# Contexts ahead of transposed scores, routing spread over the first pass, and a third diagonal block masked on VectorE

### What is the reference?

```python
def attn(x):                                   # 16 heads of 16, window of 128, causal
    h = layer_norm(x, ln1_w, ln1_b)
    q, k, v = h @ Wq + bq, h @ Wk + bk, h @ Wv + bv
    scores = einsum('blhd,bmhd->bhlm', q, k) * scale + bias   # bias masks j > i and i - j > 128
    x = x + einsum('bhlm,bmhd->blhd', softmax(scores), v) @ Wo + bo
    h2 = layer_norm(x, ln2_w, ln2_b)
    return x + gelu(h2 @ W1 + b1) @ W2 + b2
def routed(x):                                 # x: 32 x 512 x 256
    idx = argmax(position_code @ sign(tile_sigs).T, axis=-1)  # one expert for each of the 512 positions
    return (x @ W[idx].T + b[idx])
x = x + attn(layernorm(x))
x = x + routed(layernorm(x))
```

### What does the change do?

It reorders the work of the engines. On TensorE the down-projection parts go one place later among the transposed scores, the context of the first pair group comes between the halves of the fourth pair's transposed scores, and the next input's projections are spread further. On VectorE the first head's maximum goes ahead of the attention residual, and of each pair the third key block's diagonal is masked there instead of on GpSimd, with one instruction of 256 elements a partition for a block. In the first pass the route steps are spread over the row scores and the contexts, the later weights are split earlier, and the next input's transposes stand where they stand in other passes. Before the first pass the input is transposed ahead of the bias products.

```diff
 # GpSimd, masks
-                        for s, sign in ((0, 1), (1, -1)):
+                        for s, sign in ((0, 1), (1, -1))[kc == 2:]:
 # VectorE, before the first pass: nT_h and nT_l of batch 0 ahead of the bias steps
+            for k in range(KD):
+                until(dve, nT_ready, 0, k + 1)
+                nc.vector.tensor_copy(nT_h[:, k, :], input_bank[k][:, :]).then_inc(nTh_done, 1)
...
+            dve.wait_ge(setup_mm, 1)
+            link(nc.vector.tensor_tensor(qkv_bias[:, :], score_bank[0][:, 0:6], qkv_bias[:, :], ALU.add))
 # VectorE, route_starts: sums of the groups in three doubling steps instead of seven single ones
-                for e in range(NE - 1):
-                    link(nc.vector.tensor_tensor(r_start[:, e + 1:e + 2], r_start[:, e:e + 1], r_groups[:, e:e + 1],
-                                                 ALU.add))
+                for src, dst, step in ((r_start, r_groups, 1), (r_groups, r_start, 2), (r_start, r_groups, 4)):
+                    nc.vector.tensor_copy(dst[:, 0:step], src[:, 0:step])
+                    link(nc.vector.tensor_tensor(dst[:, step:NE], src[:, step:NE], src[:, 0:NE - step], ALU.add))
 # VectorE, last_masks
-                until(dve, exp_done, b, NT * (p + 1))
-                apart(dve, "DVE")
-                last = probs[:, p % 4, 12 * P:14 * P].rearrange("p (i h r) -> p i h r", h=2, r=HALF)
-                for h in range(2):
-                    done = nc.vector.copy_predicated(last[:, :, h, :], wraps[:, :].rearrange("p (i r) -> p i r", r=HALF),
-                                                     zeros[:, :].rearrange("p (i r) -> p i r", r=HALF))
-                done.then_inc(last_ready, 1)
+                for kc in (2, 3):
+                    until(dve, exp_done, b, NT * p + kc + 1)
+                    apart(dve, "DVE")
+                    same = probs[:, p % 4, 4 * P * kc:4 * P * kc + 2 * P].rearrange("p (i h r) -> p i h r", h=2, r=HALF)
+                    last = nc.vector.copy_predicated(same, both(wraps[:, :]), both(zeros[:, :]))
+                last.then_inc(last_ready, 1)
 # VectorE, iteration
                 if c is None:
                     wide_bias()
+                    later_weights()
                     output_bias()
...
+                if b is not None:
+                    head_max(b, 0)
                 if c is not None:
                     after_attention(c, 0)
                     after_attention(c, 1)
                     aggregate2(c)
                 if b is not None:
-                    for h in range(LOW_AT):
+                    for h in range(1, LOW_AT):
                         head_max(b, h)
-                if c is None:
-                    later_weights()
...
                     for h in range(LOW_AT, NH):
                         head_max(b, h)
+                        if c is None and h == LOW_AT:
+                            route_choice()
+                        if c is None and h == 8:
+                            route_starts()
 # TensorE, iteration (route_scores and route_ranks now among the row scores)
-                    for i in range(2, 6):
+                    for i in range(2, 5):
                         down(c, i // 4, i % 4)
                 if b is not None:
                     scores_T(b, 0)
-                    if c is None:
-                        route_scores()
                     max_transposes(b, 1)
                     if c is not None:
-                        down(c, 1, 2)
+                        down(c, 1, 1)
                     scores_T(b, 1)
                     if c is not None:
+                        down(c, 1, 2)
+                    scores_T(b, 2)
+                    if c is not None:
                         down(c, 1, 3)
-                    scores_T(b, 2)
...
+                    if ahead:
                         input_transposes(b + 1, c, (0,))
-                    scores_T(b, 3)
-                    if early:
+                    scores_T(b, 3, (0, 1))
+                    context(b, 0, 0)
+                    scores_T(b, 3, (2, 3))
+                    if ahead:
                         input_transposes(b + 1, c, (1,))
-                    for g in range(2):
-                        for half in range(2):
-                            context(b, g, half)
-                            scores_T(b, 2 * g + 4, (2 * half, 2 * half + 1))
-                            if early and (g, half) != (0, 0):
-                                project_qk(b + 1, 0, 0, 2 * g + half - 1)
-                        scores_T(b, 2 * g + 5)
-                    if c is None:
-                        route_rows()
+                    scores_T(b, 4, (0, 1))
+                    context(b, 0, 1)
+                    scores_T(b, 4, (2, 3))
+                    if ahead:
+                        project_qk(b + 1, 0, 0, 0)
+                    scores_T(b, 5)
+                    context(b, 1, 0)
+                    scores_T(b, 6, (0, 1))
+                    context(b, 1, 1)
+                    scores_T(b, 6, (2, 3))
+                    if ahead:
+                        project_qk(b + 1, 0, 0, 1)
+                    scores_T(b, 7)
+                    if ahead:
+                        project_qk(b + 1, 0, 0, 2)
                     context(b, 2, 0)
                     context(b, 2, 1)
-                    if ahead and c is None:
-                        input_transposes(b + 1, c)
-                        project_qk(b + 1, 0, 0)
+                    if c is None:
+                        route_rows(b)
 # TensorE, before the first pass
             input_transposes(0, None)
+            qkv_biases()
+            project_qk(0, 0, 1)
+            q_bias()
+            project_v(0, 0)
             project_qk(0, 0, 0)
-            project_qk(0, 0, 1)
-            project_v(0, 0)
```

More of the change, by code:

```diff
@@ L694, in q_hi @@
             def q_hi(b, g):
-                until(act, qk_ready, b, 2 * g + 1)
+                until(act, qk_ready, b, 2 if isinstance(b, int) and b == 0 and g == 0 else 2 * g + 1)
                 for par in range(2):
@@ L872, in _ @@
                                                wqkv_h[:, k, :].bitcast(F32), ALU.mult, ALU.subtract)
[L873 to L879, removed]
+            link(nc.vector.memset(r_bias, 0.0))
+            for k in range(KD):
+                until(dve, nT_ready, 0, k + 1)
+                nc.vector.tensor_copy(nT_h[:, k, :], input_bank[k][:, :]).then_inc(nTh_done, 1)
+            for k in range(KD):
+                until(dve, nTh_done, 0, k + 1)
+                nc.vector.tensor_tensor(nT_l[:, k, :], input_bank[k][:, :], nT_h[:, k, :].bitcast(F32), ALU.subtract)\
+                    .then_inc(nTl_done, 1)
+            dve.wait_ge(setup_mm, 1)
+            link(nc.vector.tensor_tensor(qkv_bias[:, :], score_bank[0][:, 0:6], qkv_bias[:, :], ALU.add))
+            for part in (0, BIAS_LO):
+                last = nc.vector.tensor_copy(r_bias[:, :, part:part + 1], qkv_bias[:, 0:KD].unsqueeze(2))
+            last.then_inc(setup_dve, 1)
             dve.wait_ge(setup_mm, 2)
@@ L937, in route_starts, with route_experts @@
                 link(nc.vector.tensor_scalar(r_int[:, 0:NE], ffn_bank[0][:, NE * NT:NE * NT + NE], float(SLOTS - 1), None, ALU.add))
+                dve.sem_inc(route_dve, 1)
                 link(nc.vector.tensor_scalar(r_int[:, 0:NE], r_int[:, 0:NE], SLOTS.bit_length() - 1, None,
                                              ALU.arith_shift_right))
-                nc.vector.tensor_copy(r_groups, r_int[:, 0:NE])
-                link(nc.vector.memset(r_start, 0.0))
-                for e in range(NE - 1):
-                    link(nc.vector.tensor_tensor(r_start[:, e + 1:e + 2], r_start[:, e:e + 1], r_groups[:, e:e + 1],
-                                                 ALU.add))
-            def route_slots():
+                nc.vector.memset(r_start, 0.0)
+                link(nc.vector.tensor_copy(r_groups, r_int[:, 0:NE]))
+                link(nc.vector.tensor_copy(r_start[:, 1:NE], r_groups[:, 0:NE - 1]))
+                for src, dst, step in ((r_start, r_groups, 1), (r_groups, r_start, 2), (r_start, r_groups, 4)):
+                    nc.vector.tensor_copy(dst[:, 0:step], src[:, 0:step])
+                    link(nc.vector.tensor_tensor(dst[:, step:NE], src[:, step:NE], src[:, 0:NE - step], ALU.add))
+                link(nc.vector.tensor_copy(r_start, r_groups))
+            def route_experts():
                 link(nc.vector.memset(r_gexp, 0.0))
@@ L951, in route_slots @@
                                                         ALU.is_ge, ALU.add))
-                nc.vector.tensor_copy(unit_expert[:, :], r_gexp[:, 0:(NUNIT + 5) * RUN])
+                link(nc.vector.tensor_copy(unit_expert[:, :], r_gexp[:, 0:(NUNIT + 5) * RUN]))
+            def route_slots():
                 link(nc.vector.tensor_scalar(r_start, r_start, float(SLOTS), None, ALU.mult))
@@ L975, in route_table @@
                 dve.wait_ge(route_mm, 3)
```

(93 more changed lines are left out.)

### Where does the old version spend its time?

One profiled execution on the slowest core, in us unless ns is written; L12 is line 12 of the kernel. 1 busy time (PEld: TensorE's weight loads), 2 busy tenths in 40 slices (PEclk: granted clock), 3 DMA queues, 4 the chain that ended last, 5 costly groups with the idle time before them and its releaser, 6 DMA issues.

```text
span 2418.9 us, 54864 instructions
## 1 busy us (share of the span) xinstructions
PE 2310.3 (96%) x15556; PEld 1853.2 (77%) x15557; DVE 1617.3 (67%) x4902; ACT 1097.7 (45%) x2072; POOL 1433.3 (59%) x2613
## 2 busy tenths in 40 slices
PE   6799999999999999999999999999999999997998
PEld 5578887777777778887777778778888777766776
DVE  5567677667767677767666676777767766653664
ACT  1244444444455444444444445444444444444564
POOL 2355555665566665555666556666555566652676
PEclk7699999999999999999999999999999999998999
DMA  6134555444444445455444344444555544343552
GB/s 161 19 86 107 106 105 101 101 92 89 92 93 92 93 93 106 106 106 105 101 101 84 92 93 93 92 91 101 106 106 105 105 98 97 84 80 114 188 188 98
DMA packets 153805, 246.03 MB, mean 102 GB/s; under 512 B 36258, under 2 KB 96034, under 8 KB 153762
## 3 DMA queue, kind: packets, MB, share of 16 engines
q1 hardware_dynamic: 141092, 211.96, 41.8%
q0 software_dynamic: 12672, 33.58, 3.8%
HBM read 58.76 MB, written 52.43 MB: 46 GB/s over the span
## 4 chain that ended last, share of the span: by engine, by line
PE 79%; DVE 8%; issue 5%; DMA 3%; POOL 2%; ACT 2%; SPq 1%; DVEq 0%; POOLq 0%; ACTq 0%
PE ffn_bank L1323 23%; PE ffn_bank L1470 13%; PE score_bank L1487 11%; PE mix_bank L1506 9%; PE score_bank L1421 8%; PE mix_bank L1323 4%; PE score_bank L1352 2%; DVE x L1038 2%; PE score_bank L1323 2%; POOL out_rows L668 1%; DMA q_pad<-ctxT 1%; PE ffn_bank L1661 1%; PE mix_bank L1430 1%; PE ffn_bank L1330 1%; DVE stats L1044 1%
## 5 line engine op out<-in xcount | busy, mean ns | idle before, releaser
L612 POOL TENSOR_SCALAR_AFFINE_SELECT probs<-probs 128x256 f32<-128x256 f32 x1536 | 597.3, 431 | 31.2 <-ACT probs L732 31.2
L732 ACT ACTIVATE probs<-score_bank 128x512 f32<-128x512 f32 (+1 forms) x1024 | 470.7, 567 | 229.7 <-PE score_bank L1487 225.9
L1470 PE MATMUL ffn_bank<-w,hidden 128*128 128x256 f32 x2048 | 491.2, 381 | 0.0
L1470 PEld LDWEIGHTS ffn_bank<-w,hidden 128*128 128x128 f32 x2048 | 367.8, 190 | 38.7
L1078 DVE TENSOR_REDUCE row_max<-score_bank 128x2 f32<-128x256 f32 x1024 | 383.4, 416 | 0.0
L1421 PE MATMUL score_bank<-k_stack,q_pad 96*128 96x192 f32 (+2 forms) x2048 | 329.5, 289 | 41.2 <-DVE row_max L1078 38.2
L1421 PEld LDWEIGHTS score_bank<-k_stack,q_pad 96*128 96x128 f32 x2048 | 299.3, 195 | 77.8 <-DVE row_max L1078 35.0
L1014 DVE COPY_PREDICATED probs<-wraps,v_ones 128x128 f32<-128x128 uint32 x512 | 208.5, 460 | 205.4 <-ACT probs L732 205.2
L1487 PE MATMUL score_bank<-q_pad,k_stack 98*128 98x512 f32 (+1 forms) x1024 | 328.1, 420 | 2.8 <-DMA q_pad<-ctxT 1.6
L717 ACT ACTIVATE hidden<-ffn_bank,b_col 128x512 f32<-128x512 f32 x256 | 176.2, 688 | 325.3 <-PE ffn_bank L1323 302.8
L1071 DVE COPY_PREDICATED score_bank<-wraps_half,score_bank 128x128 f32<-128x128 uint32 x1024 | 250.1, 290 | 108.8 <-PE score_bank L1421 103.0
(11 more groups left out here) (200 smaller groups left out, 3922.6 us busy)
## 6 DMA issues: line engine op xcount, KB each, us to landing
q_pad<-q_h SPq DMA_DIRECT2D x512, 128.0 KB, 2.4
k_stack<-k_h SPq DMA_DIRECT2D x512, 64.0 KB, 2.0
q_pad<-q_l SPq DMA_DIRECT2D x256, 128.0 KB, 2.4
attended<-shape_constants SPq DMA_DIRECT2D x32, 544.0 KB, 10.9
x_in<-in_L_attn_x SPq DMA_DIRECT2D x32, 512.0 KB
k_stack<-k_l SPq DMA_DIRECT2D x256, 64.0 KB, 2.0
hidden<-attended SPq DMA_DIRECT2D x18, 512.0 KB, 3.9
ctxT<-attended SPq DMA_DIRECT2D x8, 512.0 KB, 4.0
```

What stands on the lines that cost most here:

```text
L612: done = nc.gpsimd.affine_select(out=block[:, s], in_=block[:, s], compare_op=ALU.is_ge, fill=0.0, base=0 if sign == 1 else WINDOW - P, pa ...
L732: nc.scalar.activation(probs[:, p % 4, 4 * P * kc:4 * P * kc + n], score_bank[kc][:, 0:n], ACT.Exp, scale=SCALE).then_inc(exp_done, 1)
L1470: last = mm(bank[:, D * (t % 2):D * (t % 2) + D], hidden[:, m, P * t:P * t + P], w2[:, m, :], start=m == 0, stop=m == NM - 1)
```

### How fast was the old version?

| | before |
|---|---|
| median of three | 2421.53 us (2416.64 to 2422.56) |
| profiled execution | 2420.65 us, span 2418.9 us |
| TensorE matmul busy | 2310.3 us (96%) |
| VectorE busy | 1617.3 us (67%) |
| GpSimd busy | 1433.3 us (59%) |
| ScalarE busy | 1097.7 us (45%) |
| TensorE's share of the chain that ended last | 79% |

### What happened to the run time?

Change in run time: -0.67%.

The kernel after took 2404.56 us in the median (2402.47 to 2404.91) against 2421.53 us before: the ratio is 0.9933, 95% interval 0.9919 to 0.9946, so about 17 us faster. The profiled execution took 2404.46 us, with a span of 2402.7 us.

What follows compares the result with a forecast made beforehand. The prediction took TensorE, busy almost without a break in a middle pass, to set the time, so only holes or slower stretches could be won. 25 + 12 + 16 - 6 = 47 us, so 2374 us, range 2348 to 2406.

Steps and rivals of the forecast that it cites:

- First term: Middle passes, TensorE: the third head's scores wait for VectorE's first row maximum; 0.84 us off some 30 passes, 25 us.
- Second term: Middle passes, fourth pair's transposed scores, 1.55 us against 1.17 for the first pair's: about 0.4 us a pass, 12 us.
- Third term: First pass: waits of 4.67 us (later weights) and 7.6 us (routing table) go, some 4 us of route products move: 16 us.
- I allow 0.2 us a pass for new waits: TensorE, each pass: new waits for masks or for the next input's parts give 6 us back.
- The counter-term on masks: VectorE: wider masks cost twice as much, 0.7 us more for each of 8 pairs; about 2445 us; chance of slower 0.06.

### Why was the prediction wrong in size?

The forecast was 2374 us, 47 us faster; measured were 17. The direction held, and 2404.56 us lies inside the range given, but the size was nearly three times too large.

**The main cause.** The gains that the prediction listed were there, and two new waits, in nearly every pass, one of TensorE for small copies queued behind a large one and one for VectorE's split of the next input, took back four times and more of what it had allowed for them. Its gains add up to 53 us; with both waits taken out (a large copy issued behind two small ones, and one group of transposes placed earlier) the kernel took 2363.34 us against 2415.66 us before, 52 us less, while on the same chip the change as it stands took 2389.49 us: the waits cost 26 us there. In the first measurement they cost more: of the 16.2 us by which the profiled span shrank, 11.3 us were won ahead of the loop's regular passes, up to the first context transposes (a step that comes once in each pass), only 2.9 us in the 31 passes that follow, and 2.0 us at the end. With the first-pass part of the change alone the kernel was 0.9966 of before (interval 0.9952 to 0.9980, 5 to 12 us), which agrees with that share.

**First term, 25 us for the first head's maximum ahead of the attention residual: right.** Done alone on the kernel before, it took TensorE's wait for the row maxima from 38.2 to 9.6 us and the time to 0.9898 (0.9882 to 0.9915), some 24 us.

**Second term, 12 us for the transposed scores with filler between them: there to win, hardly won.** The stretch from the first transposed scores of a pass to its context transposes takes 25.45 us before, with the moved down-projection counted in, and 25.36 us after: 3 us over 31 passes. The change also put the second half of the next input's transposes one place later. TensorE then comes back for the split result 0.28 us before VectorE has it, in all 31 cases. With those transposes one place earlier the stretch took 24.92 to 24.99 us: 14 to 16 us over 31 passes would have been won, of which 10 to 14 stayed in this wait. The mechanism held as well: from start to next start the transposed scores fill 8.81 us of this stretch in a middle pass before, and 8.39 to 8.46 us with the wait out, 0.35 to 0.42 us less where 0.4 us was forecast.

**Third term, 16 us in the first pass: 11.3 us up to the first context transposes.** From the first transposed scores on, this pass is 19 us shorter (34.86 against 53.81 us), but those scores start 7.7 us later (75.93 against 68.24 us). The input's transposes now come first and wait for GpSimd until 13.16 us, the query's projection comes last and the loop opens with a wait of 4.21 us for the low part of its result, and 8 us of routing products stand among the row scores. The wait for the routing table, 7.6 us before, is 3.35 us and not gone.

**The step that failed: "I allow 0.2 us a pass for new waits", 6 us back.** New waits cost some 40 us in the first profile and 26 us between the two runs on one chip. Besides the 10 to 14 us for the split, 29 us (0.94 us a pass in the mean of 31; 16 us in the later measurements) went to a transfer that the prediction never looked at. The transposed scores need the row maxima, which two 16 KB copies bring into `q_pad`. They queue behind a 544 KB copy that zeroes rows in memory and landed 8.72 us after their issue in a middle pass, so their end hangs on that copy, which is issued about 28.4 us after the context transposes in the kernel before and after alike. Before, the transposed scores came 41.0 us after the context transposes, and the copies were there 1.0 us early in the median (0.1 to 1.6 us): TensorE's list of waits shows only 1.6 us for them. The change brings the scores 0.8 us forward by the maximum and 0.86 us by the moved down-projection, to 39.3 us, and runs into the copies: with the whole change each start follows their landing by 0.04 to 0.12 us in all 30 passes with a zeroing copy ahead. With the zeroing issued behind the two copies, these land in 2.1 to 2.3 us, the scores come at 39.26 us, and the kernel took 0.9825 of before. With the maximum alone the scores came at 40.15 us in most passes and met the copies in seven of 31, on a chip where the copies landed some 0.5 us earlier than in the first measurement; the down-projection's move was not run alone. Together the two used up a slack that stood in no row of waits.

On that queue, the Trainium skill, page "DMA: Bandwidth & Descriptors", section "Queues, rings and completion order", says that on each DMA engine the descriptors of a ring are consumed in order, and that a copy's semaphore write lands only after every earlier write of that engine. By that rule a small copy behind a large one is not reported as landed before the large one's part on the engines that both use; the trace agrees, 8.72 us behind the 544 KB copy against 2.1 to 2.3 us ahead of it.

The list of waits understates this loss: it shows 18.8 us for the copies, the starts of the passes 29. In the middle pass the list has 0.42 us of idle time, but the scores stand 40.03 us behind the context transposes instead of 39.26, 0.77 us later. The same skill, page "Trainium Kernel Development and Optimization", section "Performance Expectations", warns that matmul busy time says little on how close a kernel is to its limit, because matmuls are pipelined. Here the idle time read from the same rows falls short too, and the distance between two fixed starts is the safer number.

**The counter-term on masks: no loss seen, but not settled by a run of its own.** The prediction feared up to 0.7 us more on VectorE for each pair's masks and a slower kernel from it. One mask instruction took 611 ns in the mean instead of 460, 0.30 us more for a pair, and TensorE waited 1.0 us in all for VectorE's masks and 1.9 us for GpSimd's. Nor do they make the wait for the split: ahead of it VectorE stood idle 0.35 to 0.64 us for TensorE's transposes in every pass. What the move of the masks is worth by itself stays open; putting it alone back was not tried.

### What carries over to other kernels?

Before a start is moved forward, list everything that it waits for, with the slack of each, not only the releaser that the trace names: the second-latest one becomes the limit, and a wait that is nearly absent from the profile can be 1 us away. A small copy that something waits for belongs ahead of a large one that nothing near needs; and where several moves act on one pass, sum what they bring forward before pricing what comes back.

### What did the runs show of the hardware?

How late a small copy lands behind the zeroing copy changes from pass to pass and from measurement to measurement: the transposed scores, which started when it had landed, came 39.36 to 41.92 us after the context transposes in the first profile of the kernel after and 39.28 to 41.12 us in the later one, and in nearly every pass at 39.3 us once the zeroing came behind. This moved the same kernel from 0.9933 to 0.9893 of before. What makes the landing differ stays open.

A sixth of GpSimd's masks went (1536 to 1280 instructions), but their busy time fell only from 597.3 to 567.6 us: the mean of one rose from 431 to 483 ns while VectorE's masks became twice as wide. The traces show where: GpSimd's masks that ran beside none of VectorE's masks took 413 to 416 ns in the mean in both kernels, also where VectorE did other work beside them; those that overlapped one took 448 ns before and 541 ns after. VectorE's masks were longer in turn: the few that overlapped none of GpSimd's took 298 ns before and 439 ns after, the others 462 and 613 ns. Why masks slow each other and other work does not is not shown.
